# A causal mask added by TensorE in one of three maximum units, and a plain maximum on VectorE

**Profile.** One profiled execution on the slowest core, in us unless ns is written; L12 is line 12 of the kernel. 1 busy time (PEld: TensorE's weight loads), 2 busy tenths in 40 slices (PEclk: granted clock), 3 DMA queues, 4 the chain that ended last, 5 costly groups with the idle time before them and its releaser, 6 DMA issues.

```text
span 199.3 us, 3350 instructions; the slowest of 8 cores (187.3 to 199.3 us)
## 1 busy us (share of the span) xinstructions
PE 172.0 (86%) x1051; PEld 116.3 (58%) x1051; DVE 142.8 (72%) x453; ACT 122.3 (61%) x233; POOL 86.3 (43%) x119
## 2 busy tenths in 40 slices
PE   4879975999999999999997999779679947999860
PEld 2758754667585766857544455537456833678630
DVE  3579799878789887788981040798987319799952
ACT  6296574868596785836656376635755609359711
POOL 8818036534566443231524122365705506358622
PEclk9999999999999999999997599999999995599996
DMA  4412797020200102000000004920000194001001
GB/s 81 133 26 66 168 273 235 2 54 3 53 0 18 39 0 56 0 3 0 2 0 5 0 0 90 264 74 0 0 0 0 38 206 186 0 0 54 0 3 54
DMA packets 6098, 10.89 MB, mean 55 GB/s; under 512 B 1008, under 2 KB 2288, under 8 KB 5824
## 3 DMA queue, kind: packets, MB, share of 16 engines
q1 hardware_dynamic: 6080, 10.67, 20.8%
HBM read 8.14 MB, written 0.56 MB: 44 GB/s over the span
## 4 chain that ended last, share of the span: by engine, by line
PE 55%; DVE 11%; issue 10%; DMA 7%; ACT 6%; POOL 5%; POOLq 1%; ACTq 0%; DVEq 0%
PE ps L678 12%; PE ps L696 11%; PE ps L648 9%; DMA sbc<-shares 6%; PE ps L626 6%; POOL k_head L592 4%; PE ps L782 4%; PE ps L797 3%; DVE ps L1047 3%; DVE hs L1162 2%; PE ps L662 2%; DMA shares<-scT 2%; PE ps L660 1%; ACT k_head L961 1%; PE ps L755 1%
## 5 line engine op out<-in xcount | busy, mean ns | idle before, releaser
L1047 DVE CUSTOM_DVE_ANT_0 ps<-ps,neg 128x512 f32<-128x512 f32 (+3 forms) x128 | 60.5, 512 | 13.4 <-PE ps L648 12.9
L910 ACT ACTIVATE probs<-ps 128x512 f32<-128x512 f32 (+1 forms) x96 | 49.0, 527 | 20.4 <-PE ps L678 20.1
L541 POOL TENSOR_SCALAR_AFFINE_SELECT probs<-probs 128x128 f32<-128x128 f32 x64 | 24.7, 406 | 63.3 <-ACT probs L910 63.3
L678 PE MATMUL ps<-q_full,k_head 128*128 128x512 f32 (+3 forms) x128 | 43.7, 386 | 1.1 <-ACT probs L910 0.6
L592 POOL TENSOR_TENSOR k_head<-hs,k_head 128x512 fp32r<-128x512 f32 x19 | 29.8, 1580 | 29.8 <-ACT k_head L961 29.7
L1162 DVE TENSOR_TENSOR hs<-hs,sbc 128x512 f32<-128x512 f32 x32 | 29.1, 943 | 17.1 <-DMA sbc<-shares 16.2
L648 PE MATMUL ps<-k_head,q_base 128*128 128x512 f32 (+3 forms) x128 | 37.1, 333 | 2.1 <-ACT k_head L991 1.2
L678 PEld LDWEIGHTS ps<-q_full,k_head 128*128 128x128 f32 x128 | 23.2, 194 | 19.9 <-ACT probs L910 10.2
L951 ACT ACTIVATE hs<-ps,packed 128x512 f32<-128x512 f32 x32 | 21.9, 686 | 10.5 <-PE ps L782 10.5
L797 PE MATMUL ps<-k_head,w2h 128*128 128x512 f32 x64 | 26.4, 422 | 2.0 <-DVE k_head L1155 1.0
L961 ACT ACTIVATE k_head<-hs 128x512 fp32r<-128x512 f32 x32 | 19.8, 626 | 13.0 <-DVE hs L1162 12.9
(11 more groups left out here) (116 smaller groups left out, 218.5 us busy)
## 6 DMA issues: line engine op xcount, KB each, us to landing
sbc<-shares SPq DMA_DIRECT2D x16, 256.0 KB, 7.4
sbc<-w_in SPq DMA_DIRECT2D x2, 1024.0 KB, 9.3
k_head<-high SPq DMA_DIRECT2D x30, 64.0 KB, 2.0
wqk<-wqk_in SPq DMA_DIRECT2D x4, 128.0 KB, 4.6
xT<-xT_in SPq DMA_DIRECT2D x2, 256.0 KB, 6.0
x_tok<-x_tok_in SPq DMA_DIRECT2D x2, 256.0 KB, 9.6
out<-o_tok SPq DMA_DIRECT2D x4, 128.0 KB, 1.9
packed<-packed_in SPq DMA_DIRECT2D x1, 146.0 KB, 4.8
```

The lines of the kernel that those rows point to most:

```text
L541: G.affine_select(out=v, in_=v, compare_op=ALU.is_ge, fill=0.0, base=0, pattern=pattern, channel_multiplier=-1).then_inc(causal, 1)
L678: mm = nc.tensor.matmul(ST[n % 2][:, at:at + T - P * i], k_head[:, GH * g + j, P * i:P * i + P], q_full[:, (NG * b + g) % 2, P * i:T], sta ...
L910: A(probs[:, gg % 2, j, at:at + width], ST[n % 2][:, 0:width], ACT.Exp).then_inc(exp_done, 1)
L1047: ins = V.tensor_tensor_reduce(scores, scores, neg[:, T - P * (i + 1):T], 1.0, MASKED, ALU.add, ALU.max, smax[:, GH * g + j, i:i + 1])
```

**Old kernel.**

- median of 3 runs: 202.39 us
- the profiled execution: 201.04 us
- its span, slowest core (core 5): 199.3 us
- spans of the eight cores: 187.3 to 199.3 us
- mean granted TensorE clock, core by core: 0.948 to 0.995
- PE busy: 172.0 us (86%)
- DVE busy: 142.8 us (72%)
- ACT busy: 122.3 us (61%)
- POOL busy: 86.3 us (43%)

**Computes.**

```python
# x: (16, 512, 128); 16 heads of 8
q, k, v = projections of x, each (B, T, H, D)
scores = jnp.einsum('bqhd,bkhd->bhqk', q, k) * attn_scale[0]
scores = jnp.where(mask[None, None], -jnp.inf, scores)   # chunks of 64 tokens
attn = jax.nn.softmax(scores, axis=-1)                   # takes the maximum of each query's row
out = jnp.einsum('bhqk,bkhd->bqhd', attn, v).reshape(B, T, C)
x = _layernorm(x + out @ Wo.T + bo)
x = _layernorm(x + experts(x))
```

**Change tried.** In a head's second maximum unit (384 + 128 columns, one full bank) TensorE adds the mask to the two diagonal blocks, which lie side by side in columns 256 to 511: one more matmul of the identity with a copy of the mask in the matmul's number type, summed onto the scores in PSUM. VectorE then takes the maxima of the bank's four blocks of 128 columns in one plain `tensor_reduce`; three of them belong to query tile 2 and one to tile 0. Once for each group of four heads, `neg_max` first reduces those three to one. The other two units are as before.

```diff
@@ -24,6 +24,7 @@
 SPLIT = 3
 EPS = 1e-5
 MASKED = -3.0e38
+PARTS = 3
 VW = 32
 HU = E * HID // P
 UNITS = 3
@@ -232,7 +233,8 @@
         q_base = sb("q_base", [P, 3, T], F32R)
         k_head = sb("k_head", [P, HEADS, T], F32R)
         q_full = sb("q_full", [P, 2, T], F32R)
-        smax = sb("smax", [P, HEADS, NT])
+        smax = sb("smax", [P, HEADS, PARTS + NT])
+        neg_r = sb("neg_r", [P, 2 * P], F32R)
         nmax = sb("nmax", [P, 2, NT, P], F32R)
         probs = sb("probs", [P, 2, GH, HALF_EXP])
         v_aug = sb("v_aug", [P, NT, HEADS, VW])
@@ -303,6 +305,7 @@
         v_ones_set = sem("v_ones_set")
         lgT_set = sem("lgT_set")
         nmax_set = sem("nmax_set")
+        neg_r_set = sem("neg_r_set")
         ident_r_set = sem("ident_r_set")
         bias_set = sem("bias_set")
         wg_set = sem("wg_set")
@@ -647,7 +650,15 @@
                 for i, at in MAX_UNITS[u]:
                     mm = nc.tensor.matmul(max_bank(n)[1][:, at:at + P * (i + 1)],
                                           q_base[:, (NG * b + g) % 3, P * i:P * i + P],
-                                          k_head[:, h, 0:P * (i + 1)], start=True, stop=True, skip_group_check=True)
+                                          k_head[:, h, 0:P * (i + 1)], start=(at == 0), stop=(u != 1),
+                                          skip_group_check=True)
+                if u == 1:
+
+                    if n == 1:
+                        pe.wait_ge(ident_r_set, 1)
+                        pe.wait_ge(neg_r_set, 1)
+                    mm = nc.tensor.matmul(max_bank(n)[1][:, 2 * P:T], ident_r[:, :], neg_r[:, :], start=False, stop=True,
+                                          skip_group_check=True)
                 mm.then_inc(sm_done, 1)
 
             def max_rows(n):
@@ -1022,6 +1033,9 @@
             V.tensor_tensor(wg_r[:, 1, :], wg, wg_r[:, 0, :].bitcast(F32), ALU.subtract).then_inc(wg_set, 1)
             dve.wait_ge(ident_set, 1)
             V.tensor_copy(ident_r[:, :], ident[:, :]).then_inc(ident_r_set, 1)
+            dve.wait_ge(mask_set, 1)
+            V.tensor_copy(neg_r.rearrange("p (n c) -> p n c", n=2),
+                          neg[:, T - P:T].unsqueeze(1).broadcast_to([P, 2, P])).then_inc(neg_r_set, 1)
 
             def stack_qk(n):
 
@@ -1042,10 +1056,13 @@
                 dve.wait_ge(sm_done, n + 1)
                 if n == 0:
                     dve.wait_ge(mask_set, 1)
-                for i, at in MAX_UNITS[u]:
-                    scores = max_bank(n)[1][:, at:at + P * (i + 1)]
+                if u == 1:
+                    ins = V.tensor_reduce(smax[:, GH * g + j, 0:PARTS + 1], tiles(max_bank(n)[1]), AX.X, ALU.max)
+                else:
+                    i = MAX_UNITS[u][0][0]
+                    scores = max_bank(n)[1][:, 0:P * (i + 1)]
                     ins = V.tensor_tensor_reduce(scores, scores, neg[:, T - P * (i + 1):T], 1.0, MASKED,
-                                                 ALU.add, ALU.max, smax[:, GH * g + j, i:i + 1])
+                                                 ALU.add, ALU.max, smax[:, GH * g + j, PARTS + i:PARTS + i + 1])
                 ins.then_inc(smax_done, 1)
 
             def neg_max(n):
@@ -1056,7 +1073,9 @@
                 if n >= 2:
 
                     dve.wait_ge(mr_done, n - 1)
-                m = smax[:, GH * g:GH * g + GH, :].rearrange("p h i -> p i h")
+                heads = smax[:, GH * g:GH * g + GH, :]
+                link(V.tensor_reduce(heads[:, :, PARTS + 2], heads[:, :, 0:PARTS], AX.X, ALU.max))
+                m = heads[:, :, PARTS:PARTS + NT].rearrange("p h i -> p i h")
                 to = nmax[:, g % 2].rearrange("p i (h r) -> p i h r", r=ROWS)
                 at = SPLIT * D
                 link(V.tensor_scalar(to[:, :, :, at], m, -1.0, None, ALU.mult))

```

**After the run.** The edit cost 2.4% of the run time.

The changed kernel takes 208.14 us (206.76 to 208.53, 4 runs) against 202.15 us for the kernel before, measured beside it: a ratio of 1.0244, with a 95% interval of 1.0193 to 1.0296. It is slower by 6.0 us by the medians and by 4.9 us by the ratio, well over twice what was forecast and outside the range. The chip has a second, slower state, in which the cores of one die show a lower clock; all ratios here leave such executions out, while the medians hold every one.

A forecast was written before the change was run, and what follows sets the result against it. TensorE was taken to set the pace from 45 to 95 us, with VectorE even before that. Plus 3 us, less 1 us, and a few tenths made about 2 us more: 204.3 us, range 201.8 to 206.3.

The forecast's parts named there:

- TensorE sets the pace in the middle of the attention: From 45 to 95 us TensorE is busy 25.00 and 24.89 of 25 us, VectorE only 20.77 and 20.06.
- The matmul costs 0.15 us a head, and about 3 us in all: Over 32 heads about 4.8 us of TensorE's time; the 20 or so in the full stretches pay some 3 us.
- VectorE's shorter work gives back about 1 us before 45 us: Where both engines are even, VectorE's maxima take 0.62 instead of 0.76 us a head; this may return about 1 us.
- The rows of maxima start later, which costs a few tenths: At the end of each group's maxima, a later start costs a few tenths; added reduction and wait about 0.25 us.
- The strongest way to the other side: TensorE often waits for VectorE's maximum banks; the matmul fits into gaps, about 200.8 us; chance of faster 0.22.

**Why the prediction was wrong.**

The forecast was 204.3 us, about 2 us more than before, and at most 206.3; the changed kernel takes 208.14. The main cause of the slowdown is the small reduction that was added to VectorE's `neg_max`, once for each group of four heads: it makes the instruction behind it start after one of GpSimd's instead of before it, and TensorE waits for the result. With this reduction put into the kernel before, alone and with its output unused, the time rose from 201.87 to 207.38 us (ratio 1.0218, interval 1.0164 to 1.0273). With it taken out of the changed kernel, the time was 202.87 us, no different from the 202.45 before (ratio 1.0019, interval 0.9976 to 1.0061), where the whole change takes 208.14. The collision with GpSimd itself accounts for a part of these 5.3 us: 2.6 us in the groups of four heads.

- **TensorE sets the pace in the middle of the attention.** Right. With the mask's matmul added alone, every full group of four heads grew, and VectorE's slack did not help: 11.84 us became 12.36.
- **The matmul costs 0.15 us a head, and about 3 us in all.** Right for the matmul alone: 0.13 us a head by the groups, 2.0 us from the first to the last of them by the medians of the eight cores (3.15 us between the two cores with the shortest first group), and 204.84 against 202.45 us as a whole (ratio 1.0126, interval 1.0044 to 1.0208).
- **VectorE's shorter work gives back about 1 us before 45 us.** Right in direction, and too large in the trace. The shorter hold itself was sized well: the next instruction of VectorE could start 0.61 us after the plain reduction, where 0.62 had been estimated and the masked pair took 0.76. With the matmul in both kernels, the plain reduction of the bank shortened the first group by 0.39 us (10.91 to 10.52) and no other. The times of the two kernels, 204.84 and 202.87 us, are further apart than that. The trace shows no reason for the rest, and the intervals of their ratios to the kernel before, 1.0044 to 1.0208 and 0.9976 to 1.0061, overlap. Matmul and shorter hold together, without the added reduction, cost 0.4 us in the time, where the forecast had 3 less 1; no run shows the reason for this 1.6 us.
- **The rows of maxima start later, which costs a few tenths.** This step failed, and by itself it carried the measured time out of the forecast's range: without the reduction the changed kernel took 202.87 us, inside it, and with it 208.14. The reduction was counted as a duration, 0.25 us in each of eight groups, and set against VectorE's slack. It does last only 0.17 us, with 0.20 us from its start to the next. But `neg_max` is a chain of linked instructions at whose end TensorE stands, and in two of the groups GpSimd starts a subtraction of 1.3 us just then. Before the change VectorE's last instruction began 0.22 us after the chain did and 0.32 us ahead of GpSimd's, and took 0.40 us. After it, the instruction began 0.65 us after the start of the chain and 0.11 us behind GpSimd's, and took 1.22 us, ending 0.05 us after GpSimd's, and the groups took 13.53 us where the one between them, without this collision, took 12.52. Only 0.20 us of the delay of 0.43 is the reduction's own; the other 0.22 comes from a second GpSimd instruction, its masking of the exponentials, which now ran beside the middle instruction of the chain and stretched it from 0.19 to 0.41 us. Twice 1.01 us, and some 0.6 us more in the last group, where a GpSimd instruction of 0.61 us stretches the same instruction to 0.55; each other full group grew by 0.15.
- **The strongest way to the other side, that VectorE's longer hold on a bank is what TensorE often waits for.** It did not happen. With the hold shortened (0.61 us instead of 0.76) and the matmul left in, the full groups still took 12.36 us.

That the two instructions collide, and do not merely stand beside each other, was shown by moving GpSimd's subtractions. With them one slot later in the changed kernel, VectorE's last instruction took 0.19 or 0.20 us in all the full groups, the three from the second `max_rows` to the fifth took 12.5 us each, and the time was 205.72 us instead of 208.14 (ratios to the kernel before of 1.0156 and 1.0244, with overlapping intervals). From the second `max_rows` to the eighth it saved 2.0 us; the same move in the kernel before saved nothing there, and 0.5 us in the time.

The Trainium skill has this as a rule, in "SBUF — State Buffer", under "Who interferes with whom": a VectorE instruction with two SBUF inputs needs the read port that it shares with GpSimd, and while a GpSimd instruction that reads SBUF holds it, it is blocked until that one is done. The trace agrees: the stretched instruction reads two SBUF tiles, and it ended 0.05 us after the GpSimd instruction, at a length (1.13 to 1.24 us) that has to do with GpSimd's work and not with its own 16 numbers to a partition.

What stays open: the groups account for 3.1 of the 5.3 us between the change and the change without its reduction, and for about 3.3 of the 5.5 us that the reduction costs alone. Of the remainder the traces show what it looks like. From the last `max_rows` to the last exponential a core took 14.1 us wherever TensorE's granted clock was 1.00 throughout, which is 31 of the 64 cores of the eight kernels, and 15.0 to 16.6 us on the other 33, where it fell to the lower level, 1.2 GHz, for a part of it. On one core with the reduction alone, which took 16.5 us, the granted clock was 0.72 and 0.60 in the two stretches of 5 us from 110 us on, after TensorE had been busy for 5.00 of the 5 us from 102 us on and for 3.31 of the next 5; on another core of the same execution, which took 14.1 us, the clock stayed at 1.00, after 5.00 and 3.92 us. What is not shown is that the reduction brings this on: the longer end stood on five of eight cores with the reduction alone, but on three in the whole change, on two in the kernel before, and on six in the kernel before with GpSimd's subtractions moved, which was not slower at all. One profiled execution of each kernel does not settle it.

**What to carry to other kernels.**

A small instruction on an engine with slack can be dear if another engine waits at the end of its chain. Before adding one, look at the timeline for what the other engines start within a few tenths of a microsecond of that chain's end. Here it was GpSimd beside a VectorE instruction that reads two SBUF tiles, and beside a `tensor_scalar` that reads one. Where such a pair is found, move the one that nobody waits for; and price a merge of two instructions together with the step that it needs later to join their results, since here the saving was in the wide instructions and the bill came from the narrow one.

**What the runs showed that was not expected.**

- GpSimd stretched more of `neg_max` than the one instruction. In the full groups the second instruction of the chain took 0.40 to 0.42 us in every kernel, whether it was the one with two SBUF inputs (in the chain of two) or the `tensor_scalar` with one (in the chain of three), and GpSimd's masking of the exponentials ran beside it. In all eight kernels, on all their cores, every instruction of `neg_max` that took more than 0.3 us, 555 in all, ended 0.03 to 0.05 us after a GpSimd instruction. In the first group, where GpSimd ran nothing beside it, the chain of two took 0.18 and 0.19 us (first two rows below, core 2 of the kernel before). Where it met a long GpSimd instruction, the `tensor_scalar` took 1.32 us (last two rows, core 5). The added `tensor_reduce` took 0.17 or 0.18 us each time, also beside GpSimd's masking (at 43.23 us on core 0 of the changed kernel).

```profile
20.32 0.18 DVE L1062 TENSOR_SCALAR nmax<-smax 128x16 fp32r<-128x16 f32 x1
...
20.53 0.19 DVE L1063 SCALAR_TENSOR_TENSOR nmax<-smax,nmax 128x16 fp32r<-128x16 f32 x1
...
30.30 1.32 DVE L1062 TENSOR_SCALAR nmax<-smax 128x16 fp32r<-128x16 f32 x1
30.30 1.27 POOL L556 TENSOR_TENSOR x_tok<-x_tok,bo 128x512 f32<-128x512 f32 x1
```

- On the kernel before, the first distance was 10.9 us on two cores and 12.0 to 12.1 on the other six, and the second was 13.24 on one core against 11.84. With the mask's matmul alone, or with the change less its reduction, all eight cores had 10.5 to 10.9 and 12.5. So with the matmul six of eight cores had a shorter first group than before, by 1.0 us and more. That may be why the matmul cost 2.4 us in the time, and 0.4 us with the plain reduction beside it, where the two cores with the shortest first group before show 3.15 us; it was not tried by itself.
